# Attention maxima: the hole mask moves from VectorE's scan to products on TensorE

**Profiler page.** How to read it: one execution, slowest core, us unless ns; L and a number is a source line. 1 busy time by engine, 2 the same in 40 slices (tenths; PEclk the granted TensorE clock), 3 DMA queues, 4 the chain that set the end, 5 groups by cost and what they waited for, 6 DMA issues and landing times. The chain is left out here.

```text
span 4001.3 us, 82488 instructions
## 1 busy us (share of the span) xinstructions
PE 3332.1 (83%) x20226; PEld 1639.8 (41%) x20227; DVE 2746.1 (69%) x3688; ACT 1589.2 (40%) x2188; POOL 970.8 (24%) x1056
## 2 busy tenths in 40 slices
PE   3577787778999688879989984999899989979995
PEld 2233333334445377776455552333222233332223
DVE  5788877535666466651132226999799999989995
ACT  2034567502222265541021112221588832218883
POOL 2777765666666322210000001000100000000000
PEclk8999999989999899989999996999899999989997
DMA  2345667787777587876647745111253331113343
GB/s 73 104 147 197 227 232 258 280 300 245 253 250 243 201 259 228 233 214 216 229 154 252 258 158 148 60 55 41 83 147 118 107 102 57 57 41 115 114 129 69
DMA packets 359816, 666.09 MB, mean 166 GB/s; under 512 B 134695, under 2 KB 221661, under 8 KB 358695
## 3 DMA queue, kind: packets, MB, share of 16 engines
q1 hardware_dynamic: 236288, 361.30, 28.7%
q10 hardware_dynamic: 98346, 252.14, 18.1%
q0 software_dynamic: 25088, 51.43, 5.0%
HBM read 431.81 MB, written 208.20 MB: 160 GB/s over the span
## 5 line engine op out<-in xcount | busy, mean ns | idle before, releaser
L1778 DVE SCALAR_TENSOR_TENSOR pw<-ex,c_full 128x1564 f32<-128x1564 f32 x400 | 680.9, 1784 | 35.2 <-ACT ex L1293 30.3
L1293 ACT ACTIVATE ex<-psum 128x782 f32<-128x782 f32 x800 | 609.8, 826 | 77.8 <-PE psum L2215 59.9
L1740 DVE CUSTOM_DVE_ANT_0 masked<-psum,masks 128x1784 bf16<-128x1784 f32 x320 | 552.2, 1785 | 64.8 <-ACT masks L1266 43.9
L841 POOL DMA_INDIRECT gat<-a_table,gidx x480 | 513.1, 1069 | 190.1 <-issue 113.5
L1834 PE MATMUL psum<-one_src,one_dst 128*128 x1872 | 384.7, 341 | 182.9 <-DVE one_dst L1467 148.9
L1465 DVE TENSOR_SCALAR one_src<-iota_sub,src_low 128x800 f16 x936 | 367.3, 434 | 148.1 <-PE psum L1834 65.6
L2224 PE MATMUL psum<-pw,vaug 128*32 128x391 f32 x3200 | 348.8, 508 | 30.0 <-DVE pw L1778 9.6
L1834 PEld LDWEIGHTS psum<-one_src,one_dst 128*128 x1872 | 174.3, 98 | 375.0 <-issue 294.3
L1266 ACT ACTIVATE masks<-masks,far 128x3128 bf16<-128x3128 bf16 x40 | 115.5, 2900 | 423.2 <-DMA masks<-ct_parts 423.2
L1098 ACT ACTIVATE r<-psum,vec 128x1024 f32<-128x1024 f32 x98 | 118.0, 1204 | 378.1 <-PE psum L1975 333.6
L2031 PE MATMUL psum<-w2s,r_in 128*128 128x128 f32 x1568 | 205.7, 286 | 25.8 <-issue 13.5
(11 more groups left out here) (353 smaller groups left out, 4893.2 us busy)
## 6 DMA issues: line engine op xcount, KB each, us to landing
c_full<-c_whole SPq DMA_DIRECT2D x80, 977.5 KB, 5.1
r_edges<-r ACTq DMA_DIRECT2D x98, 512.0 KB, 4.7
r_in<-r_edges ACTq DMA_DIRECT2D x98, 512.0 KB, 3.8
c_ring<-ct_parts SPq DMA_DIRECT2D x100, 480.0 KB, 4.3
c_whole<-c_sum ACTq DMA_DIRECT2D x100, 400.0 KB
a_edges<-gat SPq DMA_DIRECT2D x148, 256.0 KB
a_in<-a_edges ACTq DMA_DIRECT2D x74, 512.0 KB, 4.6
c_ring<-ct_parts SPq DMA_DIRECT2D x100, 320.0 KB, 3.6
```

The costliest lines, as they stand in the source:

```text
L841: g.indirect_dma_start(to, None, a_table, bass.IndirectOffsetOnAxis(ap=rows, axis=0)).then_inc(landed, 16)
L1293: a.activation(ex[:, step_slot(n // 2), (n % 2) * 2 * CW:(n % 2 + 1) * 2 * CW].rearrange("p (h t) -> p h t", h=2), psum[:, o:o + 2 * BANK] ...
L1740: v.tensor_tensor_reduce(out=masked[:, n % 2, 0:count * width].rearrange("p (c t) -> p c t", c=count), in0=psum[:, first * BANK:(first + c ...
L1778: v.scalar_tensor_tensor(pw[:, step_slot(k), :].rearrange("p (h t) -> p h t", h=HQ), ex[:, step_slot(k), :].rearrange("p (h t) -> p h t", ...
```

**Old kernel.**

| | us |
|---|---|
| median of three runs | 4011.37 |
| the profiled execution | 4002.94 |
| its span on the core | 4001.3 |
| VectorE busy | 2746.1 (69%) |
| TensorE busy in products | 3332.1 (83%) |
| scans of the maxima on VectorE (line 1740, x320 + x80) | 552.2 + 142.8 |
| products of the maxima on TensorE (lines 2180 and 2185) | 173.0 + 189.3 |
| masks on ScalarE (line 1266, x40) | 115.5 |
| idle time of VectorE ahead of the scans, until a mask was ready | 43.9, in 2 places |

**Reference program.**

```python
q = (x @ Wq.T + bq).reshape(n, NUM_HEADS, HEAD_DIM)
k = (x @ Wk.T + bk).reshape(n, NUM_HEADS, HEAD_DIM)
v = (x @ Wv.T + bv).reshape(n, NUM_HEADS, HEAD_DIM)
scores = jnp.einsum('ehd,ehd->eh', q[src], k[tgt]) / np.sqrt(HEAD_DIM)
m = jax.ops.segment_max(scores, tgt, num_segments=n)
p = jnp.exp(scores - m[tgt])
s = jax.ops.segment_sum(p, tgt, num_segments=n)
weighted = v[src] * (p / s[tgt])[..., None]
out = jax.ops.segment_sum(weighted, tgt, num_segments=n).reshape(n, DIM) @ Wo.T + bo
```

**Patch.** The two sets of PSUM banks become three, of three, two and two banks. TensorE first multiplies the mask by a negative identity into each bank (start=True) and then adds the scores on top (start=False), so a bank holds score minus mask. VectorE takes the maximum with a plain reduction, without the mask. The products into the eighth bank are gone. TensorE now waits for the mask, and VectorE no longer does.

```diff
-MAX_GROUPS = ((0, 4, 446, 0), (4, 3, 448, 4 * 446))
-SPARE = (2, 6)
+MAX_GROUPS = ((0, 3, 448, 0), (3, 2, 446, 3 * 448), (5, 2, 446, 3 * 448 + 2 * 446))
+THIRDS = len(MAX_GROUPS)
...
-                        hold("dve", dve, S["mask_ready"], b + 1 + quad * NB)
-                        for n in range(halves):
-                            first, count, width, c0 = MAX_GROUPS[n % 2]
-                            hold("dve", dve, S["s_free"], b * halves + n + 1 + quad * NB * halves)
-                            hold("dve", dve, S["s_psum"], b * halves + n + 1 + quad * NB * halves)
-                            v.tensor_tensor_reduce(
-                                out=masked[:, n % 2, 0:count * width].rearrange("p (c t) -> p c t", c=count),
-                                in0=psum[:, first * BANK:(first + count) * BANK].rearrange(
+                        for n in range(parts):
+                            hold("dve", dve, S["s_psum"], b * parts + n + 1 + quad * NB * parts)
+                            first, count, width, c0 = MAX_GROUPS[n % THIRDS]
+                            v.tensor_reduce(
+                                out=mx[:, r, n // THIRDS, n % THIRDS:n % THIRDS + 1],
+                                in_=psum[:, first * BANK:(first + count) * BANK].rearrange(
                                     "p (c t) -> p c t", c=count)[:, :, 0:width],
-                                in1=mask_rows(r)[:, c0:c0 + count * width].rearrange("p (c t) -> p c t", c=count),
-                                scale=1.0, scalar=-3e38, op0=ALU.subtract, op1=ALU.max,
-                                accum_out=mx[:, r, n:n + 1]).then_inc(S["s_free"], 1)
+                                op=ALU.max, axis=AX.XY).then_inc(S["s_free"], 1)
...
-                def block_scores(b):
-                    for n in range(halves):
-                        hold("pe", pe, S["s_free"], b * halves + n + 1 + quad * NB * halves)
-                        first, count, width, c0 = MAX_GROUPS[n % 2]
-                        for c in range(count):
-                            last = t.matmul(bank(first + c, width), kp[0:KQK, n // 2, ds(b * P, P)],
-                                            query(quad, n // 2)[0:KQK, c0 + c * width:c0 + (c + 1) * width],
-                                            start=True, stop=True)
-                        last.then_inc(S["s_psum"], 1)
-                        for c in range(SPARE[n % 2]):
-                            t.matmul(bank(7, 448), kp[0:KQK, n // 2, 0:P], query(quad, n // 2)[0:KQK, 0:448],
-                                     start=True, stop=True)
+                def five_scores(i):
+                    for r in range(RING):
+                        b = i * RING + r
+                        pe.wait_ge(S["mask_ready"], b + 1 + quad * NB)
+                        for n in range(parts):
+                            hold("pe", pe, S["s_free"], b * parts + n + 1 + quad * NB * parts)
+                            first, count, width, c0 = MAX_GROUPS[n % THIRDS]
+                            for c in range(count):
+                                t.matmul(bank(first + c, width), identn[:, :],
+                                         mask_rows(r)[:, c0 + c * width:c0 + (c + 1) * width],
+                                         start=True, stop=True)
+                            for c in range(count):
+                                last = t.matmul(bank(first + c, width), kp[0:KQK, n // THIRDS, ds(i * (RING * P) + r * P, P)],
+                                                query(quad, n // THIRDS)[0:KQK, c0 + c * width:c0 + (c + 1) * width],
+                                                start=False, stop=True, skip_group_check=True)
+                            last.then_inc(S["s_psum"], 1)
```

More of the change, by code:

```diff
@@ L48 @@
 BANK = 512
-MAX_GROUPS = ((0, 4, 446, 0), (4, 3, 448, 4 * 446))
-SPARE = (2, 6)
-assert 4 * 446 + 3 * 448 == VW
+MAX_GROUPS = ((0, 3, 448, 0), (3, 2, 446, 3 * 448), (5, 2, 446, 3 * 448 + 2 * 446))
+THIRDS = len(MAX_GROUPS)
+assert sum(count * width for _, count, width, _ in MAX_GROUPS) == VW
 CHUNKS = [(c, min(BANK, NP - c)) for c in range(0, NP, BANK)]
@@ L312, in gnn @@
         mask_last = sb("mask_last", [P, NP], bf16)
-        masked = sb("masked", [P, 2, 4 * 446], bf16)
-        mx = sb("mx", [P, RING, 2 * HQ], f32)
+        mx = sb("mx", [P, RING, HQ, THIRDS], f32)
         mxs = sb("mxs", [P, NB, HQ], f32)
@@ L734, in load_masks @@
                             hold("sp", sp, S["s_free"],
-                                 i * (RING * 2 * HQ) + ((r + 1 - RING) * 2 * HQ + 2 + quad * NB * 2 * HQ))
+                                 i * (RING * THIRDS * HQ) + ((r + 1 - RING) * THIRDS * HQ + THIRDS
+                                                             + quad * NB * THIRDS * HQ))
                         sp.dma_start(mask_rows(r), ct_parts[ds(i * (RING * P) + r * P, P), :]
@@ L1729, in _ @@
                 if not quad:
-                    dve.sem_inc(S["s_free"], 2)
-                halves = 2 * HQ
+                    dve.sem_inc(S["s_free"], THIRDS)
+                parts = THIRDS * HQ
                 with dve.Fori(0, NB // RING) as i:
@@ L1734, in _ @@
                         b = i * RING + r
-                        hold("dve", dve, S["mask_ready"], b + 1 + quad * NB)
-                        for n in range(halves):
-                            first, count, width, c0 = MAX_GROUPS[n % 2]
-                            hold("dve", dve, S["s_free"], b * halves + n + 1 + quad * NB * halves)
-                            hold("dve", dve, S["s_psum"], b * halves + n + 1 + quad * NB * halves)
-                            v.tensor_tensor_reduce(
-                                out=masked[:, n % 2, 0:count * width].rearrange("p (c t) -> p c t", c=count),
-                                in0=psum[:, first * BANK:(first + count) * BANK].rearrange(
+                        for n in range(parts):
[4 more added lines that the diff above has]
+                                in_=psum[:, first * BANK:(first + count) * BANK].rearrange(
                                     "p (c t) -> p c t", c=count)[:, :, 0:width],
-                                in1=mask_rows(r)[:, c0:c0 + count * width].rearrange("p (c t) -> p c t", c=count),
-                                scale=1.0, scalar=-3e38, op0=ALU.subtract, op1=ALU.max,
-                                accum_out=mx[:, r, n:n + 1]).then_inc(S["s_free"], 1)
-                    dve.wait_ge(S["s_free"], (i + 1) * (RING * halves) + 2 + quad * NB * halves)
+                                op=ALU.max, axis=AX.XY).then_inc(S["s_free"], 1)
+                    dve.wait_ge(S["s_free"], (i + 1) * (RING * parts) + THIRDS + quad * NB * parts)
                     v.tensor_reduce(out=mxs[:, ds(i * RING, RING), :].rearrange("p b h -> p (b h)"),
-                                    in_=mx[:, :, :].rearrange("p b (h c) -> p (b h) c", c=2), op=ALU.max,
+                                    in_=mx[:, :, :, :].rearrange("p b h c -> p (b h) c"), op=ALU.max,
                                     axis=AX.X).then_inc(S["maxima_made"], 1)
@@ L2188, in _ @@
                 if quad:
-                    with pe.Fori(0, EARLY_BLOCKS) as b:
-                        block_scores(b)
+                    with pe.Fori(0, EARLY_BLOCKS // RING) as i:
+                        five_scores(i)
                     pe.wait_ge(packed, 16 * (PACKS * QUADS + PACKS // 2))
-                    with pe.Fori(EARLY_BLOCKS, NB) as b:
-                        block_scores(b)
-                else:
-                    with pe.Fori(0, NB) as b:
-                        block_scores(b)
+                    with pe.Fori(EARLY_BLOCKS // RING, NB // RING) as i:
+                        five_scores(i)
+                else:
+                    with pe.Fori(0, NB // RING) as i:
+                        five_scores(i)
```

**Predicted.** VectorE was taken to set the pace of the maxima stage. Scans adding 5 to 10 us over 200 heads and stage starts adding 6 us made 11 to 16 us over 4,011, so 4,025 us; range 4,005 to 4,070 us.

**Outcome.** About level: a run takes 0.25% less time than it did.

| | before | after |
|---|---|---|
| median of 17 runs each, us | 4000.53 | 3993.77 |
| lowest and highest | 3989.73, 4015.42 | 3980.1, 4000.07 |
| ratio, 95% interval | | 0.9975, 0.9964 to 0.9987 |
| span of the profiled execution | 4001.3 | 3978.4 |
| scans of the maxima, VectorE busy | 695.0 | 691.6 |

The changed kernel is faster by a quarter of a per cent, 5 to 14 us by the interval. With 17 runs the kernel before also stands at 4000.53 us and not at the 4011.37 us of its first three. The two profiled spans differ by 22.9 us, but 13.3 us of that lie ahead of the first maxima stage, where nothing was changed: ScalarE begins its first mask at 2453.95 us in place of 2467.22 us. The profiled execution of the changed kernel is also the fastest of its 17. The stages themselves are the better measure, with one profiled execution of each kernel.

The account below looks back on a forecast made before the run.

Parts of the forecast that it names:

- The likeliest class: Whole kernel: time within 0.5% of before, chance 0.55; faster by over 0.5% had 0.07, slower by over 0.5% 0.38.
- the step that failed: Maxima stage: VectorE sets the pace at 3.44 us a head, nothing idle between; TensorE's clock should stay high after the change.
- The scans: VectorE's scans: dropping the mask operand gains nothing per column; three cost 3.47 us a head, 5 to 10 us over 200 heads.
- The split behind the 3.47 us: Three scans per head on VectorE: 3.26 us of columns plus 3 x 0.07 us besides.
- The feared case: VectorE's plain reductions do not overlap: 0.15 us besides the columns each, 3.71 us a head, kernel 4,070 us; no separate chance.
- The start: Start of each stage: first products wait for ScalarE's first mask, low clock at first; 3 us per stage, 6 in all.
- TensorE has room: TensorE in the maxima stage: 14 products need 2.6 us of the 3.5, so it stays behind VectorE.
- The three sets: PSUM banks in the maxima stage: three sets let TensorE run ahead of VectorE; no size given.

**Why the prediction was wrong.**

The time was forecast at 4,025 us over a base of 4,011 us, 14 us slower, within 4,005 to 4,070 us. It came out at 3993.77 us against 4000.53 us, ratio 0.9975 (0.9964 to 0.9987). The likeliest class, within 0.5%, was the one that came, but the direction was wrong and the time lies below the range. About 11 us of the miss are the base, whose median of three runs was 11 us above that of seventeen.

- **The main cause of the gain, and the step that failed.** The prediction took VectorE's undisturbed pace of 3.44 us a head for the whole stage of the kernel before, and of TensorE's clock it said only that it would stay high after the change. It had not been high before. After every five blocks VectorE pauses for a small reduction, TensorE waits 1.63 us, and in seven of eight such places its granted clock then fell to 1.2 GHz for a few microseconds. With 15 products a head at half the clock VectorE ran short of scores, and a period of five blocks took 71.2 to 72.6 us and not 70.2 us. After the change no period is disturbed: the eight took 10.6 us less. The pause is still there. What keeps the clock up is that half of the products now read 128 rows, through the identity, in place of 96. With only the spare products of the kernel before changed, to 128 rows of a constant against an identity, the kernel took 0.9976 of before and the two stages 710.4 us in place of 720.9 us; with the same products and data at 96 rows, the stages took 720.9 us. The mask products of the change at 96 rows brought the low clock back in five periods of eight, but the stages then took 715.2 us, only 3.1 us more than with the change. So by the traces the change has two holds on the slow periods: its rows keep the clock up, and the three sets with 14 products a head, which were not parted, make a fall cheap and would have won 5.7 of the 8.8 us alone. The time of the whole kernel does not show those 5.7 us clear of noise: with the mask products at 96 rows it took 0.9993 of before (0.9977 to 1.0008).
- **The trace had it.** The list of waits before the change had VectorE waiting 20.6 us, 23 times, for TensorE's scores. The prediction read one steady stretch and put no price on them. About 1 us at each of the eight pauses is the pause itself. The rest, some 13 us, are single waits of 0.1 to 1.9 us in the heads behind the pauses and at the two starts, where TensorE ran at the low clock.
- **The scans cost what was forecast.** Taking the mask operand off them was said to bring nothing per column, and three plain scans to take about 3.47 us a head. They take 3.46 us against 3.44 us. The split behind the 3.47 us was not sound, though. The prediction read 1.06 ns a column from the two scans, which makes 3.32 us for 3,128 columns and not its 3.26 us. The reductions give 1.04 ns a column (1,344 columns in 1.557 us, 892 in 1.086 us), so 3.26 us of columns, and 0.07 us besides for each. The feared case, reductions that don't overlap and 3.71 us a head, did not come: their durations add up to 3.73 us, and each starts about 0.09 us ahead of the end of the one before. The Trainium skill, page "VectorE: DVE Perf Modes", section "Two Vector instructions with no wait between them", says that a Vector instruction that is held, which goes by the partitions at which operands start, starts only when every earlier one has finished. These reductions all start at the same partition, and the 0.09 us agree that they are not held.
- **The pause became shorter.** The prediction did not count it: from the last small reduction to the next scan it is 0.84 us after (2600.07 to 2600.91) and 1.17 us before (2612.46 to 2613.63). Eight times 0.33 us is 2.6 us, which pays for most of 160 heads at 0.02 us each. What shortened it was not tried; the loop now has one counted wait per scan where it had two, and none for the mask.
- **The start was mis-sized.** Three microseconds a stage were forecast for scores that begin only with the first mask. The first scan does come 2.3 us later behind that mask (5.7 us from its start in place of 3.4 us), as said. But the first small reduction comes only 0.9 us later, in both stages, 1.8 us in all, where 6 us were forecast. The kernel before lost more to the low clock in its first heads: its third head of the first stage began 9.6 us behind its first, where two heads take 6.9 us undisturbed.
- **TensorE has room**, as forecast: 14 products in 2.6 us of the 3.46 us.
- **The three sets** were credited with room to run ahead. With 14 products a head they have it: with the mask products at 96 rows, and the clock falling, a disturbed period of the changed kernel costs 0.55 us more, where one of the kernel before costs 1.1 to 2.5 us more. Three sets with the mask kept on VectorE and 14 products a head took 0.9994 of before (0.9982 to 1.0006) although they scan at 3.49 us a head.

The sum of the two stages, from the traces: eight periods -10.6 us, starts +1.8 us, together -8.8 us, which is the 720.9 to 712.1 us measured. The Trainium skill, page "TensorE: Matmul & The Clock Gate", section "A second HAM failure mode: psum-queue depth-cycling", tells of a kernel that idles TensorE briefly between groups of products as it cycles through PSUM banks, whose clock therefore swings. The trace before agrees as to the place, behind waits of 1.63 us. What the runs add is that behind waits of the same length the clock stayed up in 15 of 16 places where about half of the products read 128 rows: in eight of eight after the change, and in seven of eight with wide spare products.

**What to carry to other kernels.**

Read a stage's pace from its repeating periods, not from one clean stretch: an average over five blocks showed 1.1 to 2.5 us that no steady head showed. Where a change in TensorE's products pays without shortening the engine that sets the pace, compare the granted clock behind each pause, and try the rows of the products alone; here one edited line of spare products was worth the whole change. Better still, take the pause away: without it the old kernel ran at 0.9955 of before (0.9940 to 0.9970) and its stages took 699.6 us, against 712.1 us with the change.

**What the runs showed of the hardware.**

- The number of rows that TensorE's products read had a say in its clock. Behind waits of the same length, and with the same count of columns, the clock fell in seven of eight places when the spare products read 96 rows and in one of eight when they read 128. Over whole executions the mean clock was 0.950 and 0.955, ten of each. Why rows matter, and whether a number between would do, was not tried.
- The data of the spare products made no difference: scores, and a constant 1 against an identity, both at 96 rows, gave the same eight periods to 0.03 us.
- A plain reduction from PSUM takes as long as a custom scan of two operands. For 1,344 columns they last 1.56 and 1.55 us, from these groups of VectorE, the first of the kernel after and the second of the one before:

```profile
L1738 DVE TENSOR_REDUCE mx<-psum 128x1 f32<-128x1344 f32 x100 | 155.7, 1557 | 37.6 <-PE psum L2183 35.1 <-DVE mxs L1744 2.5
```

```profile
L1740 DVE CUSTOM_DVE_ANT_0 masked<-psum,masks 128x1344 bf16<-128x1344 f32 x78 | 121.1, 1553 | 0.0
```
